# Routed attention: small products taken over, and four engines' orders laid anew over four batches

### Which function is being tuned?

```python
sq, iq = route(x, rt_q, NQ, min(NQ * FETCH_K, SEQ))        # NQ = 128, top_k of the scores
skv, ikv = route(x, rt_kv, NKV, min(NKV * FETCH_K, SEQ))   # NKV = 256
xq, xkv = x[batch_idx, iq], x[batch_idx, ikv]
# heavy_attn:
xq, ctx = rmsnorm(xq, rms_g), rmsnorm(xkv, rms_g)
q = (xq @ w_q).reshape(b, -1, HEADS, DH).transpose(0, 2, 1, 3)
kv = jnp.einsum('bni,ihd->bhnd', ctx, w_kv)
k, v = kv[..., :DH], kv[..., DH:]
v = v * scores_kv[:, None, :, None]
k = jnp.concatenate([nk, k], axis=2)                       # one null key a head
v = jnp.concatenate([nv, v], axis=2)
attn = jax.nn.softmax(jnp.einsum('bhqd,bhkd->bhqk', q * DH ** -0.5, k), axis=-1)
o = jnp.einsum('bhqk,bhkd->bhqd', attn, v) @ w_out         # after a transpose and reshape
out = jnp.broadcast_to(null_q, x.shape).at[batch_idx, iq].set(o * sq[..., None])
return light + out
```

### Which lines change?

Six things change together.

- The rank: VectorE compares a token's tile only with its own and later tiles (`above`, `is_gt`). How many earlier tokens come before it is counted by TensorE, as column sums of those same comparisons (`later_above`), subtracted from the number of earlier tokens. For batches 0 and 1 this takes two turns at the end of the light phase.
- The gather: it yields rows, not columns, and a 129th column carries the route's weight; ScalarE copies them out (`xs`) and TensorE turns them. The separate products for the value weights are gone.
- Null key and value: `w_q` times the null key and the null value times `w_out` are made once, so that the null scores take one product a batch and the null value one product a batch, in `result`.
- Scaling of rows goes from VectorE to ScalarE; of the second group, ScalarE copies all of the turned probabilities, of the first each engine copies one half as before.
- The factor 128^0.5 of the norm is folded in before the power.
- The order of every engine is new: in a step TensorE works on b-1, b, b+1 and b+2. All steps are written out and the loop is gone.

```diff
@@ Route
+    def scale(self, act, b, par):
+        act.wait_ge(self.S["rnorm_ready"], b + 1)
...
+        self.nc.scalar.copy(self.rn[:, :, D], self.weight[:, par, :, 1])
+        for c in range(TPB):
+            ins = self.nc.scalar.activation(self.rn[:, c, 0:D], H row c, ACT.Identity, scale=self.rnorm[:, c:c + 1], bias=0.0)
...
-            if c > 0:
-                dve.tensor_scalar(self.cmp[:, r, c, 0:at], self.score[:, par, r, 0:at], own, None, ALU.is_ge, ALU.add, accum_out=count[:, self.GE, r, c:c + 1])
-            dve.tensor_scalar(self.cmp[:, r, c, at:L], ..., own, None, ALU.is_gt, ALU.add, accum_out=...)
+            ins = dve.tensor_scalar(self.above[r][c], self.score[:, par, r, at:L], own, None, ALU.is_gt, ALU.add, accum_out=...)
...
+    def later_above(self, pe, b, out):
+        for r in range(ROUTES):
+            for c in range(1, TPB):
+                at = r * (TPB - 1) + c - 1
+                for e in range(c):
+                    ins = self.nc.tensor.matmul(out[:, at:at + 1], self.above[r][e][:, (c - e) * P:(c - e + 1) * P], self.one[:, :], start=(e == 0), stop=(e == c - 1), skip_group_check=True)
+
+    def ranks(self, dve, b, out, signal):
...
@@ light phase
-        TURNS = (("xnT", "y2"), ..., ("v1", "v2"), ("y1", "v3"))
+        TURNS = (("xnT", "y2", "n0"), ..., ("v1", "v2", "n1"), ("y1", "v3"))
@@ heavy phase, TensorE
-                    for c in range(TPB):
-                        ins = nc.tensor.matmul(bank_a[:, 0:NSEL], rn[:, c, :], sel[par][:, c, :], start=(c == 0), stop=(c == TPB - 1))
+                    for k in range(KB + 1):
+                        for c in range(TPB):
+                            ins = nc.tensor.matmul(x_ps[:, k, :], sel[par][:, c, k * P:(k + 1) * P], rn[:, c, :], start=(c == 0), stop=(c == TPB - 1), skip_group_check=True)
+                def turn_chosen(b):
+                    pe.wait_ge(S["xs_ready"], b + 1)
+                    for k in range(KB + 1):
+                        ins = nc.tensor.transpose(bank_a[:, k * P:(k + 1) * P], xs[:, k, 0:D], ident[:, :])
-                def weigh(b, par):
-                    for blk in range(KB):
-                        for c in range(TPB):
-                            ins = nc.tensor.matmul(small[:, blk:blk + 1], sel[par][:, c, NQ + blk * P:NQ + (blk + 1) * P], weight[:, par, c, 1:2], ...)
-                    for k in range(PAIRS):
-                        ins = nc.tensor.matmul(small[:, 2 * k:2 * k + 2], qT[:, par, k, :], nk[:, k, :], ...)
+                    nc.tensor.matmul(small[:, 0:HEADS], xT[:, 0:NQ], null_k[:, :], ...)
...
-                        nc.tensor.matmul(av_ps[:, at, :], nv[:, at, :], prob0T[:, g, :], start=True, stop=False, skip_group_check=True)
...
                 def result(b):
+                    nc.tensor.matmul(small[:, 0:D], prob0T[:, :], null_v[:, :], start=True, stop=False)
...
-                def step(b, par):
-                    scores(b, 0); gather(b + 1); turn_probs(b - 1, 1); queries(b + 1); keys(b + 1, 0); attend(b - 1, 1); keys(b + 1, 1)
-                    result(b - 1); scores(b, 1); turn_probs(b, 0); weigh(b + 1); values(b + 1, 0); scatter(b - 1); attend(b, 0)
-                    values(b + 1, 1); null_scores(b + 1); selection(b + 1)
+                def step(b):
+                    scores(b, 1); result(b - 1); keys(b + 1, 1); counts_above(b + 2); values(b + 1, 0); scatter(b - 1)
+                    null_scores(b + 1); turn_probs(b, 0); scores(b + 1, 0); values(b + 1, 1); attend(b, 0); turn_probs(b, 1)
+                    gather(b + 2); selection(b + 1); turn_chosen(b + 2); attend(b, 1); keys(b + 2, 0); queries(b + 2)
@@ heavy phase, ScalarE
+                def picked(b):
+                    act.wait_ge(S["x_ps"], b + 1)
+                    nc.scalar.copy(xs[:, :, :], x_ps).then_inc(S["xs_ready"], 1)
...
+                def step(b):
+                    values(b, 0); turned_probs(b - 1, 0); scale_rows(b + 1); values(b, 1); squares(b + 2); turned_probs(b - 1, 1)
+                    picked(b + 1); selection(b); chosen(b + 1); exps(b, 0); outputs(b - 1); keys(b + 1, 0); queries(b + 1)
+                    result(b - 1); keys(b + 1, 1); exps(b, 1)
@@ heavy phase, VectorE
+                def step(b):
+                    prep(b + 2, 1); spare(b + 1); prep(b + 2, 2); query_weight(b); prep(b + 2, 3); sums(b, 0); maxima(b, 1)
+                    ranks(b + 2); norms(b + 2); choose(b + 2); sums(b, 1); turned_probs(b); null_scores(b + 1); prep(b + 3, 0)
+                    maxima(b + 1, 0); scattered(b - 1)
+                for b in range(-1, B + 1):
+                    step(b)
```

More of the change, by code:

```diff
@@ L533, in __init__ @@
         self.score = sb("score", [P, 2, ROUTES, L])
-        self.cmp, self.cmp_tied = sb("cmp", [P, ROUTES, TPB, L], BF16), sb("cmp_tied", [P, ROUTES, TPB, P], BF16)
+        starts = [sum(L - P * i for i in range(c)) for c in range(TPB + 1)]
+        cmp = sb("cmp", [P, ROUTES, starts[TPB]], BF16)
+        self.above = [[cmp[:, r, starts[c]:starts[c + 1]] for c in range(TPB)] for r in range(ROUTES)]
+        self.cmp_tied = sb("cmp_tied", [P, ROUTES, TPB, P], BF16)
+        self.one = sb("one", [P, 1], BF16)
+        self.base = sb("base", [P, ROUTES, TPB - 1])
+        self.rn = sb("rn", [P, TPB, D + 1])
         self.sc, self.keep = (sb(n, [P, TPB, ROUTES]) for n in ("sc", "keep"))
@@ L601, in choose, with spare @@
         ins.then_inc(self.S["sel_ready"], 1)
[L603 to L607, removed]
-        for c in range(TPB):
-            ins = dve.tensor_scalar(self.rn[:, c, :], self.m["H"][:, b * TPB + c, :], self.rnorm[:, c:c + 1], float(D) ** 0.5, ALU.mult, ALU.mult)
-        ins.then_inc(self.S["rn_ready"], 1)
+    def spare(self, dve, b, par):
         if not (isinstance(b, int) and b < 2):
@@ L670, in light_phase @@
         av_ps = ps[:, 1, :].rearrange("p (k q) -> p k q", q=P)
-        TURNS = (("xnT", "y2"), ("q0", "k0"), ("q1", "k1", "y3", "sT"), ("q2", "k2"), ("q3", "k3"), ("v0", "y0"), ("v1", "v2"), ("y1", "v3"))
+        TURNS = (("xnT", "y2", "n0"), ("q0", "k0"), ("q1", "k1", "y3", "sT"), ("q2", "k2"), ("q3", "k3"), ("v0", "y0"), ("v1", "v2", "n1"), ("y1", "v3"))
         ORDER = [name for slot in TURNS for name in slot]
-        FIRST = [name for name in ORDER if name[0] != "y" and name != "sT"]
+        FIRST = [name for name in ORDER if name[0] not in "yn" and name != "sT"]
         FIRST_BANKS = (0, 1, 6, 7)
@@ L682, in takes_turn @@
                 return isinstance(b, int) and b == CD_BATCHES
+            if name[0] == "n":
+                return isinstance(b, int) and b == B - 1
             if not isinstance(b, int):
@@ L847, in step @@
                             route.squares(act, g // 4)
+                        if g == 3 and not exists(b + 1):
+                            route.scale(act, 0, 0)
                 act.wait_ge(early_in, early_total)
@@ L1062, in choice @@
                             dve.memset(route.count[:, route.GE, :, 0:1], 0.0)
+                            dve.memset(route.one[:, :], 1.0).then_inc(route.S["one_ready"], 1)
+                            for c in range(1, TPB):
+                                dve.memset(route.base[:, :, c - 1:c], float(c * P))
                         route.prep(dve, 0, 0, 0, g - 4)
@@ L1184, in heavy_phase, with done, due @@
         PAIRED = (0, 2, 1, 3)
[L1186 to L1194, removed]
+        def done(b, op, *rest):
+            if 0 <= b < B:
+                op(b, *rest)
+        def due(b, op, *rest):
+            if route.READY <= b < B:
+                op(b, *rest)
         def exists(b):
-            return not isinstance(b, int) or 0 <= b < B
+            return 0 <= b < B
         def since(eng, signal, count):
-            if not (isinstance(count, int) and count <= 0):
+            if count > 0:
                 eng.wait_ge(signal, count)
@@ L1206, in _ @@
             def _(sp):
[L1207 to L1210, removed]
+                for b in range(route.READY, B):
+                    sp.wait_ge(S["counted"], b - 1)
+                    route.load(sp, dram, b, b % 2)
             @block.gpsimd
@@ L1323, in _, with squares, scale_rows @@
-                chosen(0)
-                queries(0, 0)
-                for g in range(NG):
-                    keys(0, 0, g)
-                for blk in range(KB):
-                    values(0, 0, blk)
-                selection(0, 0)
-                by_batch(act, step)
-                turned_probs(B - 1, 1)
-                outputs(B - 1)
-                result(B - 1)
+                def squares(b):
+                    route.squares(act, b)
+                def scale_rows(b):
+                    route.scale(act, b, b % 2)
@@ new lines, in step @@
+                def step(b):
+                    done(b, values, 0)
+                    done(b - 1, turned_probs, 0)
+                    if b + 1 > 0:
+                        done(b + 1, scale_rows)
+                    done(b, values, 1)
```

(113 more changed lines are left out.)

315 lines of the change are left out of this document (149 added, 166 removed).

### What does the profiler show before the change?

The page is one execution under the profiler, slowest core; times in us unless marked ns, Lnnn a source line. Parts: engine busy times, 40 slices in busy tenths (PEclk is TensorE's granted clock), DMA queues, the critical chain, the costliest instruction groups (busy, mean ns, idle before and its releaser), DMA issues. The chain is left out here.

```text
span 1552.1 us, 30757 instructions
## 1 busy us (share of the span) xinstructions
PE 1320.0 (85%) x9729; PEld 956.2 (62%) x9729; DVE 1180.8 (76%) x3630; ACT 1060.0 (68%) x2340; POOL 873.8 (56%) x559
## 2 busy tenths in 40 slices
PE   5674899989997998986898988956989889898898
PEld 2552466656666676665444445444878778787787
DVE  5884677767776678752456566666999999999997
ACT  3563588878765344442667767525999999999997
POOL 2662234434333133342334434326999999999996
PEclk7896999999999789896899999876999999999999
DMA  8001000000000100001323222200000000000000
GB/s 266 1 1 42 29 1 2 2 3 1 1 30 1 41 15 29 0 0 53 119 85 98 85 76 68 69 1 1 5 7 6 3 5 3 5 5 3 5 4 7
DMA packets 32740, 45.76 MB, mean 29 GB/s; under 512 B 4916, under 2 KB 23988, under 8 KB 32248
## 3 DMA queue, kind: packets, MB, share of 16 engines
q1 hardware_dynamic: 31480, 43.98, 8.6%
q10 hardware_dynamic: 1152, 0.41, 0.1%
HBM read 42.04 MB, written 2.34 MB: 29 GB/s over the span
## 5 line engine op out<-in xcount | busy, mean ns | idle before, releaser
L2394 POOL TENSOR_TENSOR e_pair<-e_ex 128x1024 f32<-128x1024 f32 x256 | 479.1, 1925 | 12.5 <-ACT e_ex L2420 12.5
L2640 DVE SCALAR_TENSOR_TENSOR e_share<-e_pair,e_best,e_ps 128x1024 f32<-128x1024 f32 x256 | 322.4, 1271 | 2.8 <-ACT e_ps L2428 1.7
L2428 ACT ACTIVATE e_ps<-e_pair,e_norm 128x1024 f32<-128x1024 f32 x256 | 284.4, 1116 | 30.3 <-DVE e_share L2640 23.4
L2537 PE MATMUL e_ps<-ident,e_share 128*128 128x128 f32 x2048 | 244.5, 273 | 0.1
L768 POOL TENSOR_TENSOR b_prob<-b_prob,b_rec 128x1024 f32<-128x1024 f32 x64 | 121.1, 1893 | 206.9 <-DVE b_rec L1010 206.9
L2537 PEld LDWEIGHTS e_ps<-ident,e_share 128*128 128x128 f32 x2048 | 227.7, 141 | 1.5 <-issue 1.1
L786 ACT ACTIVATE b_prob<-b_ps,b_nmax 128x256 f32<-128x256 f32 x256 | 117.0, 465 | 11.5 <-DVE b_nmax L999 11.2
L1776 POOL TENSOR_TENSOR d_decay<-d_grow,d_hide 128x512 f32<-128x512 f32 x64 | 83.2, 1313 | 46.4 <-DMA d_grow<-router_scores 46.2
L999 DVE TENSOR_REDUCE b_nmax<-b_ps 128x4 f32<-128x1024 f32 x64 | 77.2, 1207 | 15.6 <-PE b_ps L926 15.4
L1217 POOL TENSOR_TENSOR c_prob<-c_prob,c_rec 128x1024 f32<-128x1024 f32 x16 | 30.3, 1893 | 98.2 <-DVE c_rec L1526 98.2
L1820 ACT ACTIVATE d_decay<-d_decay,d_nsum 128x128 f32<-128x128 f32 x256 | 80.3, 390 | 5.0 <-POOL d_decay L1776 5.0
(11 more groups left out here) (366 smaller groups left out, 3110.5 us busy)
## 6 DMA issues: line engine op xcount, KB each, us to landing
d_grow<-router_scores SPq DMA_DIRECT2D x32, 512.0 KB, 3.8
r_score<-token_scores SPq DMA_DIRECT2D x8, 512.0 KB, 3.8
d_eT<-router_scores SPq DMA_DIRECT2D x64, 64.0 KB, 3.1
BC<-mod_rows SPq DMA_DIRECT2D x1, 2560.0 KB, 9.0
BC<-mod_rows SPq DMA_DIRECT2D x1, 2304.0 KB, 10.1
X<-in_x SPq DMA_DIRECT2D x8, 256.0 KB, 6.7
out<-e_y SPq DMA_DIRECT2D x32, 64.0 KB, 1.6
e_wq_rows<-in_e_wq SPq DMA_DIRECT2D x1, 1024.0 KB, 6.9
```

Of the source, the lines that this page charges most:

```text
L2394: nc.gpsimd.tensor_tensor(pair[:, h % PAIR_SLOTS, :].rearrange("p (i j) -> p i j", j=NKEYS), ex[:, c % 2, 0, h, :].unsqueeze(2).to_broadca ...
L2428: nc.scalar.activation(scaled_ps(h), pair[:, h % PAIR_SLOTS, :], ACT.Copy, scale=norm[:, c % 2, h:h + 1]).then_inc(S["share_ready"], 1)
L2537: ins = nc.tensor.matmul(g_ps[:, e, :], share[:, h % SHARE_SLOTS, e * P:(e + 1) * P], ident[:, :], is_transpose=True, start=(h == 0 and e ...
L2640: dve.scalar_tensor_tensor(out=share[:, h % SHARE_SLOTS, :], in0=pair[:, h % PAIR_SLOTS, :], scalar=best[:, c % 2, h, TOPK - 1:TOPK], in1= ...
```

### How fast was the old version?

| | |
|---|---|
| time, median of 3 runs | 1557.56 us (1552.54 to 1559.12) |
| the profiled execution's own time | 1553.94 us |
| its span | 1552.1 us |
| its mean granted TensorE clock | 0.926 |
| TensorE busy | 1320.0 us, 85% |
| VectorE busy | 1180.8 us, 76% |
| ScalarE busy | 1060.0 us, 68% |
| GpSimd busy | 873.8 us, 56% |
| first product of heavy batch 0 to the last attention output | 507.9 to about 721 us |

### What was expected?

The prediction took TensorE to set the heavy phase's pace, VectorE close behind. Net 25 us less TensorE work plus 5 us for waits and light phase, minus 3 us for turning null weights, gave 27 us: 1530 us, range 1512 to 1547.

### Faster or slower?

Run time went down by 4.4%.

The kernel after takes 1489.22 us (median of 4 runs, 1487.35 to 1490.89) against 1558.34 us of the kernel before (4 runs). The ratio is 0.9556, with a 95% interval of 0.9516 to 0.9595: 69 us less. The forecast was 1530 us, so the direction held and the size was less than half of what came.

What follows compares the result with a forecast made beforehand.

Steps and rivals of the forecast that it cites:

- the sum: Whole kernel: 25 us less TensorE work, 5 us for waits and light phase, 3 us given back; 27 us saved.
- TensorE loses 37.9 us and gains 12.5, net 25 us.: Heavy phase: small products and transposes leave TensorE, new transposes and counting products come; net 25 us less work.
- The three transposes: Heavy phase, TensorE: three added a batch, 24 at about 0.15 us, costing 3.6 us.
- the counting products: TensorE: 72 added products at no more than 0.12 us each, costing 8.9 us.
- The split gather: TensorE's gather becomes 192 short instructions: 26 us against 27.1 us recorded, taken as no difference.
- What shortens a step must come out of TensorE first.: Heavy phase: TensorE sets the pace, busy 25 to 27 us of a 27 us window, VectorE close behind.
- I take 5 us for that: Shorter TensorE waits for VectorE in the heavy phase, together with the light phase: 5 us saved.
- VectorE does not become the limit.: VectorE loses lower compares (17.0 us), row scaling (6.1 us) and half of 11.0 us of probability copies; ScalarE has room.
- The way to the other side: Heavy phase: longer gather path and written-out code stall steps 5 us beyond savings; about 1575 us; slower had chance 0.06.
- The light phase: End of the light phase: a gain counted within the 5 us shared with shorter waits for VectorE.

### Why was the prediction wrong?

The forecast was 1530 us with a range of 1512 to 1547; it is 1489.22 us. Two steps failed: the sum gave no price to TensorE's half clock, and it gave 5 us to the waits for VectorE, which were worth far more. The main cause of the measured 69 us is that less work and a better order came together. TensorE then ran the whole heavy phase at full clock, where about 66 us had been at half clock, and waited for VectorE at most 1.7 us at a time, where it had waited up to 3.3 us before a gather. Either part alone gave little: less work in the old order 10 us (1540.3 against 1550.5 us), the new order with about the old amount of work 15 us (1535.9), both together 69 us against the 1558.3 us measured beside them, or 61 against the same 1550.5. One batch (sequence) of the heavy phase went from 24.4 to 17.6 us.

- **"TensorE loses 37.9 us and gains 12.5, net 25 us."** The size of the work was nearly right. The three transposes took 4.2 us for 3.6, and the counting products, charged at 8.9 us, took 2.7 in the heavy phase, so the work that left TensorE was about 31 us and not 25. The split gather was charged at 26 us against 27.1 and took 22.9; that gain is the clock's, as two gathers before ran at half clock, in 5.5 us and not 2.8. Up to the last scatter product, TensorE's busy time fell by 58.1 us, from 197.2 to 139.2. Beside the 31 us of work this leaves 27, and half clock accounts for up to 33 (a mean clock of 0.85 over 221.7 us).
- **The missed term: the clock.** The sum took every duration as it stood, with the clock of 0.76 and 1.00 in sight, and gave no price to the clock. It fell behind two things: 16 one-column instructions in a row (behind them TensorE ran 13.6 us at 0.52 without a gap), and waits of 3.1 to 3.3 us before a gather. The change removes both, and the clock was 1.00 through all 155 us of the phase. With the one-column, two-column and four-row products put back into the new order, TensorE had no wait from 540 to 640 us and its clock still fell once a batch, to 0.59 over 3.5 us; the kernel took 1535.9 us, 47 us more than without them. A batch grew by 4.9 us there, of which the added instructions are about 4.1 and the fall about 1.7, with some idle time filled. Which of the added products does it, the run does not say. The Trainium skill, "TensorE: Matmul & The Clock Gate", Part 1, says that the clock is set by how busy TensorE has been of late and that activity releases the throttle. The falls behind idle waits of 3.1 to 3.3 us agree with it; with the small products put back, the clock fell while TensorE was shown busy 24.9 of 25 us.
- **"What shortens a step must come out of TensorE first."** This step failed for the old order. With the small products cut from TensorE and the order kept, the kernel took 1545.7 us against 1550.5, and a batch 24.3 us as before: the freed time turned into a longer wait before each gather (3.8 us at longest) and the clock fell in it. A busy share of 25 to 27 of 27 us had looked like a limit; it was partly slow clock, and behind it the engines waited for each other in turn: TensorE's gather for VectorE's one-hot rows, and VectorE, ahead of those rows, for ScalarE's exponentials (2.0 us).
- **"I take 5 us for that", the waits for VectorE.** This term was far too small. In the old order with less work on TensorE and VectorE, making VectorE's one-hot rows ahead of the second group's sums, and nothing else, took the time from 1540.3 to 1517.9 us, by 22 us. Part of that may be that the rows then no longer ran beside GpSimd, which had made some of them 1.3 us long and not 0.28. A wait of about 3 us a batch cost not 3 us but the wait and the half clock behind it, in which the next gather took 4.4 to 5.5 us and not 2.8.
- **"VectorE does not become the limit."** In part it did: it is busy 24.6 of 25 us after. With 23.7 us of the comparisons and row scalings that it had lost put back the kernel took 1503.6 us, 14 us more. That work is free only while TensorE is the longer one (1535.86 against 1535.94 us with the small TensorE products in).
- **The way to the other side**, a longer path through ScalarE, a transpose and ScalarE again that would stall every step, did not come about: the new order fills the time between gather, transposes and keys with other products, and ScalarE's wait for the gather fell from 41.2 to 17.6 us.
- **The light phase** gave about 5 us: its last output copy starts 5.6 us earlier, and from its first to its last it takes 4.8 us less (303.2 against 308.0). That and the waits together had been given 5. It is near the spread: with small products added in the heavy phase alone, the same last copy started at 501.2 us and not at 495.4.

The kernel after and every run told here have the steps of the heavy phase written out, where the kernel before loops over some. The one with TensorE's small products cut in the old order is only 0.4% below the kernel before (interval 0 to 0.7%); so writing out can't be worth more than that unless the leaner products cost time, which nothing shows. It wasn't run alone. Nor was the rest of the new order, between the one moved call and the kernel after (20.0 and 17.6 us a batch): which part of it brings the last 2.4 us stays open.

### What carries over to other kernels?

Read TensorE's busy share together with its granted clock: busy at a mean of 0.76 does about three quarters of what it would do at full clock, and what comes before a fall, here a wait of 2 to 3 us or a run of one-column products, costs its own length and then about half of the spell behind it, here of 3.4 to 13.6 us. Where two engines are each near 90% busy and wait for each other in turn, look for the operation that the other engine's next product needs and put it ahead of work that itself waits; here taking work away paid only with that. This change folded its one-column products into a product that is made anyway, as a further column, and its null products into weights made once.

### What did the runs show of the hardware?

**One-hot rows of 0.28 us took 1.3.** VectorE's comparison of 128 columns has a mean of 799 and 541 ns in the kernel before and 280 and 281 ns after. The rows are of the kernel before, then of the kernel after.

```profile
L599 DVE TENSOR_SCALAR r_first_kT<-iota_rows,r_rank 128x128 f32<-128x128 f32 x12 | 9.6, 799 | 0.0
L599 DVE TENSOR_SCALAR r_first_qT<-iota_rows,r_rank 128x128 f32<-128x128 f32 x12 | 6.5, 541 | 0.0
```

```profile
L644 DVE TENSOR_SCALAR r_first_qT<-iota_rows,r_rank 128x128 f32<-128x128 f32 x12 | 3.4, 281 | 0.0
L644 DVE TENSOR_SCALAR r_first_kT<-iota_rows,r_rank 128x128 f32<-128x128 f32 x12 | 3.4, 280 | 0.0
```

In the kernel before they run while GpSimd gates and adds a batch's rows. The timelines of the two engines side by side, GpSimd first:

```profile
615.61 1.27 POOL L1230 TENSOR_TENSOR c_t<-c_t,BC 128x512 f32<-128x512 f32 x1
617.08 1.27 POOL L1232 TENSOR_TENSOR X<-X,c_t 128x512 f32 x1 [0.20 <-POOL c_t L1230]
```

```profile
615.60 1.36 DVE L599 TENSOR_SCALAR r_first_kT<-iota_rows,r_rank 128x128 f32<-128x128 f32 x1
616.88 0.34 DVE L600 TENSOR_SCALAR r_first_kT<-iota_rows,r_rank 128x256 f32<-128x256 f32 x1
617.14 1.29 DVE L599 TENSOR_SCALAR r_first_kT<-iota_rows,r_rank 128x128 f32<-128x128 f32 x1
```

Each slow comparison ends within 0.1 us of the GpSimd operation beside it. The Trainium skill, "SBUF — State Buffer", section "SBUF: two separate sides", says that the port pair that VectorE shares with GpSimd is an exclusive lock for a whole instruction: a VectorE operation in a 2-port performance mode, or one with two SBUF inputs against a GpSimd operation that reads SBUF, and the GpSimd operation shut each other out. The 1.27 us of one and the 1.29 to 1.36 us of the other agree; in which mode the comparisons ran, the trace doesn't show. In the kernel after the same delay falls on other operations, a copy of 8 scores taking 1.20 us at 582.04, and TensorE waits at most 1.7 us at a time for VectorE.

**A phase that no edit touches differs by 10 us.** The second layer's loads, of which the first and the last start stand here for the kernel before and for the old order with less work on TensorE and VectorE, take 245.4 and 251.7 us from first to last; in the other runs they took 241.1 to 247.4.

```profile
L1744 SPq DMA_DIRECT2D d_grow<-router_scores x32: 327/342/432, 751.1 to 996.5; - x32
```

```profile
L1745 SPq DMA_DIRECT2D d_grow<-router_scores x32: 327/344/438, 733.9 to 985.6; - x32
```

So that second kernel, whose heavy phase ended 17 us earlier, shows only 9 us in its span. The cause of the difference was not sought. It changes none of the comparisons, as the start of the second layer orders the kernels in nearly the same way, but differences of less than 0.5% between them are read from the batch time and not from the whole.
